# Low projections: the sums of the pooled tokens go to GpSimd, and the pooled low part goes behind q's low parts

## The diff under test

The nine window sums of a chunk move from DVE to GpSimd, three behind each `xl`. DVE no longer begins a chunk with the sums. Its subtraction for `pl` moves from ahead of `rest` of unit 1 to behind `rest` of unit 5, the last of q.

```diff
-    POOLED_AT = 1
+    POOLED_AT = 6
...
             def window_sums(s, ct):
                 base = (WN - 1) * (CT * s + ct)
                 view = xn[:, ct, :].rearrange("p (i w) -> p i w", i=WN)
                 for i in range(1, WN):
                     if i == 1:
 
-                        dve.wait_ge(xn_done, CT * s + ct + 1)
+                        pool.wait_ge(xn_done, CT * s + ct + 1)
                         if s > 0:
-                            dve.wait_ge(pl_done, s)
+                            pool.wait_ge(pl_done, s)
                     else:
 
-                        dve.wait_ge(summed, base + i - 1)
+                        pool.wait_ge(summed, base + i - 1)
                     first = view[:, 0] if i == 1 else pool4[:, ct, :]
-                    nc.vector.tensor_tensor(pool4[:, ct, :], first, view[:, i], ALU.add).then_inc(summed, 1)
+                    nc.gpsimd.tensor_tensor(pool4[:, ct, :], first, view[:, i], ALU.add).then_inc(summed, 1)
...
+            with pool.If(roles["gpsimd"] == LOW):
                 for s in range(CHUNKS):
                     for ct in range(CT):
                         low_part(s, ct)
+                        window_sums(s, ct)
...
                 for s in range(CHUNKS):
-                    for ct in range(CT):
-                        window_sums(s, ct)
                     for n in LOW_UNITS:
                         if n in AHEAD_AT and s + 1 < CHUNKS:
                             normalise(s + 1, AHEAD_AT.index(n))
-                        if n == POOLED_AT:
+                        rest(s, n)
+                        if n == POOLED_AT - 1:
                             pooled_low(s)
-                        rest(s, n)
```

More of the change, by code:

```diff
@@ L715, in low_part, with window_sums @@
                 nc.gpsimd.tensor_tensor(xl[:, s % 2, ct, :], xn[:, ct, :], xh[:, s % 2, ct, :], ALU.subtract).then_inc(xl_done, 1)
+            def window_sums(s, ct):
+                base = (WN - 1) * (CT * s + ct)
+                view = xn[:, ct, :].rearrange("p (i w) -> p i w", i=WN)
+                for i in range(1, WN):
+                    if i == 1:
+                        pool.wait_ge(xn_done, CT * s + ct + 1)
+                        if s > 0:
+                            pool.wait_ge(pl_done, s)
+                    else:
+                        pool.wait_ge(summed, base + i - 1)
+                    first = view[:, 0] if i == 1 else pool4[:, ct, :]
+                    nc.gpsimd.tensor_tensor(pool4[:, ct, :], first, view[:, i], ALU.add).then_inc(summed, 1)
             with pool.If(roles["gpsimd"] == LOW):
@@ L733, in normalise @@
                 normalise_piece(nc, xn[:, ct, :], x_ring[:, s % 2, ct, :], mean_rstd, ct, IMW).then_inc(xn_done, 1)
[L735 to L739, removed]
-                        dve.wait_ge(xn_done, CT * s + ct + 1)
-                        if s > 0:
-                            dve.wait_ge(pl_done, s)
-                    else:
-                        dve.wait_ge(summed, base + i - 1)
-                    first = view[:, 0] if i == 1 else pool4[:, ct, :]
-                    nc.vector.tensor_tensor(pool4[:, ct, :], first, view[:, i], ALU.add).then_inc(summed, 1)
             def pooled_low(s):
```

## The computation

```python
def _lofi(x, Wl_q, Wl_kv, Wl_proj, bl_proj):
    q = (x.reshape(Bx, N, C) @ Wl_q).reshape(Bx, N, L_HEADS, HEAD_DIM).transpose(0, 2, 1, 3)
    xp = x.reshape(Bx, Hx // WS, WS, Wx // WS, WS, C).mean(axis=(2, 4))     # pooled tokens
    kv = (xp.reshape(Bx, M, C) @ Wl_kv).reshape(Bx, M, 2, L_HEADS, HEAD_DIM)
    ...
    attn = jax.nn.softmax(jnp.einsum('bhnd,bhmd->bhnm', q, k) * SCALE, axis=-1)
    out = jnp.einsum('bhnm,bhmd->bhnd', attn, v)
    ...
    return out @ Wl_proj + bl_proj
...
x = x + L0(_gn(x))     # _hifi and _lofi, concatenated
x = x + L1(_gn(x))     # displaced depthwise convolution
```

## Where the time went without the edit

| | |
|---|---|
| time, median of 3 runs | 1860.92 us (1813.28 to 1878.58) |
| profiled execution, its own time | 1817.95 us |
| span of its slowest core (core 0, low) | 1816.2 us |
| spans of the low cores 0, 2, 4, 6 | 1816.2, 1804.5, 1812.5, 1812.5 us |
| spans of the high cores 1, 3, 5, 7 | 577.2, 578.6, 578.4, 580.0 us |
| granted TensorE clock, core 0 | 0.955 |
| busy over the span: PE, DVE, ACT, POOL | 1613.6, 1485.6, 1151.7, 1393.5 us |
| busy between 122 and 146 us: PE, DVE, ACT, POOL | 18.94, 19.34, 9.85, 10.07 us of 24.00 |
| first and last start of a matmul into the projections' PSUM ring | 84.1 and 220.1 us |

### Profiler output for the unedited kernel

One profiled execution on the slowest core, in us unless ns is written; L12 is line 12 of the kernel. 1 busy time (PEld: TensorE's weight loads), 2 busy tenths in 40 slices (PEclk: granted clock), 3 DMA queues, 4 the chain that ended last, 5 costly groups with the idle time before them and its releaser, 6 DMA issues. The chain is left out here.

```text
span 1816.2 us, 28501 instructions; the slowest of 8 cores (577.2 to 1816.2 us)
## 1 busy us (share of the span) xinstructions
PE 1613.6 (89%) x10762; PEld 632.8 (35%) x10762; DVE 1485.6 (82%) x2195; ACT 1151.7 (63%) x2196; POOL 1393.5 (77%) x678
## 2 busy tenths in 40 slices
PE   0187769999999999999999999999999999998468
PEld 0154413333333333333333333333333333332147
DVE  7788688888888898898998898998888998980184
ACT  1244305667777777777777777777777777767452
POOL 3244203789998999988999999999899999889530
PEclk9998857999999999999999999999999999999788
DMA  9645315889999999999999999999999999999586
GB/s 294 220 143 170 86 35 105 181 170 192 199 200 203 197 199 198 202 198 198 201 199 196 201 207 200 199 198 195 205 201 200 201 195 195 207 200 191 119 239 149
DMA packets 110315, 339.99 MB, mean 187 GB/s; under 512 B 48602, under 2 KB 55546, under 8 KB 108922
## 3 DMA queue, kind: packets, MB, share of 16 engines
q0 software_dynamic: 46224, 252.47, 71.3%
q1 hardware_dynamic: 63722, 84.74, 16.2%
q10 hardware_dynamic: 224, 0.88, 0.1%
HBM read 59.72 MB, written 25.88 MB: 47 GB/s over the span
## 5 line engine op out<-in xcount | busy, mean ns | idle before, releaser
L1213 DVE TENSOR_REDUCE part_max<-max_ps 128x1 f32<-128x512 f32 (+2 forms) x1620 | 1184.9, 790 | 151.2 <-PE max_ps L1021 149.4
L1096 ACT ACTIVATE probs<-score_ps 128x512 f32<-128x512 f32 x1944 | 1000.7, 607 | 377.1 <-PE score_ps L1034 370.4
L1153 POOL TENSOR_TENSOR prob_sum<-prob_sum,probs 128x1536 f32<-128x1536 f32 x249 | 1008.2, 4049 | 6.3 <-DMA probs<-probs 6.0
L1021 PE MATMUL max_ps<-k_ring,q_ring 96*128 96x512 f16 (+1 forms) x2160 | 650.6, 369 | 33.3 <-DVE part_max L1213 14.9
L1034 PE MATMUL score_ps<-q_ring,k_ring 98*128 98x512 f16 x1944 | 650.0, 385 | 11.8 <-ACT probs L1096 5.7
L1138 POOL DMA_DIRECT2D probs<-probs x321 | 424.3, 1337 | 125.1 <-PE out_ps L1045 111.3
L1045 PE MATMUL out_ps<-probs,v_ring 128*32 128x384 f32 x5184 | 489.8, 496 | 0.0
L1034 PEld LDWEIGHTS score_ps<-q_ring,k_ring 98*128 98x128 f16 x1944 | 187.6, 97 | 507.7 <-ACT probs L1096 328.7
L1021 PEld LDWEIGHTS max_ps<-k_ring,q_ring 96*128 96x128 f16 x2160 | 209.1, 99 | 224.9 <-DVE part_max L1213 37.9
L1045 PEld LDWEIGHTS out_ps<-probs,v_ring 128*32 128x32 f32 x5184 | 136.1, 109 | 218.2 <-issue 144.8
L1153 POOL TENSOR_TENSOR prob_sum<-probs 128x1536 f32<-128x1536 f32 x36 | 125.0, 3473 | 49.2 <-issue 49.1
(11 more groups left out here) (139 smaller groups left out, 764.4 us busy)
## 6 DMA issues: line engine op xcount, KB each, us to landing
probs<-probs POOLq DMA_DIRECT2D x321, 768.0 KB, 8.4
pieces<-x SPq DMA_DIRECT2D x9, 1536.0 KB, 20.8
x_ring<-x SPq DMA_DIRECT2D x18, 768.0 KB, 7.6
q_ring<-q_parts SPq DMA_DIRECT2D x108, 96.0 KB, 6.3
q_parts<-q_st SPq DMA_DIRECT2D x24, 288.0 KB, 3.1
attention_out<-o_norm SPq DMA_DIRECT2D x36, 192.0 KB
att_late<-attention_out SPq DMA_DIRECT2D x4, 1152.0 KB, 18.1
xb<-x_mine SPq DMA_DIRECT2D x6, 576.0 KB, 20.5
```

The lines of the kernel that those rows point to most:

```text
L1021: last = nc.tensor.matmul(max_ps[:, b, to:to + n], q_ring[0:3 * D, t % SLOTS, qb * LANES:(qb + 1) * LANES], k_ring[0:3 * D, t // CHUNKS % ...
L1096: nc.scalar.activation(probs[:, kb % RING, at:at + BANK], score_ps[:, n % SCORE_BANKS, :], ACT.Exp, scale=SCALE).then_inc(drained, 1)
L1153: nc.gpsimd.tensor_tensor(whole, first, slot(t, 2 * pair), ALU.add).then_inc(adds_done, 1)
L1213: nc.vector.tensor_reduce(out, src, AX.X, ALU.max).then_inc(last_read if ends_tile(g) else max_read, 1)
```

## Measured

New time over old: 1.0193, so slower.

| | before | after |
|---|---|---|
| time, median (lowest to highest) | 1837.48 us (1813.28 to 1878.58) | 1851.41 us (1850.69 to 1906.35) |
| profiled execution, span of its slowest core | 1816.2 us (core 0) | 1848.9 us (core 6) |
| ratio after / before | | 1.0193, 95% interval 1.0172 to 1.0215 |
| chunk of the low projections, core 6 (from one third low half to the next) | 23.55 us once settled, the first 23.15 us | 28.50 to 29.99 us, mean 29.28 us |
| first low half to last matmul of the projections, core 6 | 73.3 to 218.7 us | 76.5 to 261.5 us |

The medians contain executions in which one die was disturbed and ran some per cent longer; the ratio leaves them out. With it the change costs 0.0193 x 1814 = 35 us (the two lowest times of before are 1813.28 and 1814.04 us). The prediction's +10 us (half a per cent) had the direction, not the size.

What follows compares the result with a forecast made beforehand. A loop of waits through one buffer of xn bounds the low projections: 8.28 us leave, 9.9 us enter, so 1.6 us a chunk, 8 us over five loops, plus some 2 us at the end: +10 us, 1870 us, from 1818 to 1890.

Steps and rivals of the forecast that it cites:

- The prediction's +10 us: Whole kernel: 8 us over five loops plus some 2 us in the last chunk; half a per cent, no change at 2%.
- the loop: Low projections: no engine is full; a loop of waits through one buffer of xn sets the pace, 23.55 us a chunk.
- what a sum costs: GpSimd in the low projections: 1.1 us a sum, estimated between 0.87 us and 1628 ns; nine bring 9.9 us into the loop.
- The product from which the forecast took its upper bound: GpSimd's product of the same size as a sum, 1628 ns; upper end of the estimate for a sum.
- the place of the pooled low part: Behind q's last rest: its 1.34 us leave the loop; TensorE's wait costs some 2 us more in the last chunk.
- what left the loop: Low projections' chunk: 4.94 us before the pooled copy, 1.34 us of pooled low part, 2.00 us of GpSimd idling; 8.28 us.
- The rival of the prediction: Low projections: sums of 1.63 us, GpSimd and DVE holding each other up; chunk some 8 us longer, about 1905 us; slower 0.08.

## Looking back

### Why the prediction missed the size

**The measured cause.** The change costs 35 us (ratio 1.0193) because the low projections run in one loop through a single buffer of the normalised tokens, and GpSimd's nine sums came into that loop, together with a new wait for a late pooled low part (DVE's subtraction behind ScalarE's pooled copy of the sums). A chunk of 1536 tokens, one round of the loop, grew from 23.55 to 29.28 us on average. GpSimd's part of it, from the start of the first to the end of the third low half (a low half is its subtraction for one of the three tiles), grew from 11.63 to 18.75 us: six sums of 1.03 us behind the first two low halves, 3.10 us of standing still, less the 2.00 us of idle time that had been there. With the pooled low part back at its old place, the sums still on GpSimd, the kernel took 1.0099 times the time before, about 18 us more; so the sums by themselves are half of the loss, and the late place on top of them is the other 17 us. With the pooled low part alone moved and the sums on DVE it took 1.0061 times, about 11 us, by another way: there DVE's own next sums came late.

**Luck: the time.** The measured 1851.41 us lies inside the predicted 1818 to 1890 us. But the forecast of 1870 us was +10 us on a median of 1860.92 us, and with one more run that median is 1837.48 us. The start was too high and the growth too small, and the two errors partly cancelled.

**Right: the loop, and what a sum costs.** The prediction said that no engine is full in this stage and that a loop of waits sets its pace; that GpSimd's work comes into the loop one operation behind the other; and that a sum costs some 1.1 us. A sum took 0.99 us and started every 1.03 us. (The product from which the forecast took its upper bound, 1.63 us on average, ran from 0.99 to 1.71 us: its mean hid that the fastest cost what the sum does.) With one sum of three left the low halves and the sums between them took 11.97 us instead of 16.15 us, and the kernel 0.9942 times the time before instead of 1.0099. The Trainium skill, "GPSIMD Engine Reference", Engine selection, puts an elementwise operation with two inputs at about twice DVE's time on GpSimd. The trace agrees: 0.99 us against 0.55 us of the same add on DVE before.

**Wrong: the place of the pooled low part.** The prediction let its 1.34 us leave the loop and charged 2 us for it once, in the last chunk, where TensorE waits; that end took 4.5 us more. It also overlooked one of the waits in the diff: the first sum of a chunk waits until the pooled low part of the chunk before has read the one buffer of sums. As long as DVE made both, in that order, this wait was free. Across two engines it showed as 3.10 us a loop on GpSimd, ended by DVE's pooled low part, 15.5 us in five loops. With two buffers of the sums the wait was gone and the ratio fell from 1.0193 to 1.0133; some 1.5 us a chunk came back as longer sums of the first tile.

**Wrong: what left the loop.** The 4.94 us between the third low half and ScalarE's pooled copy did fall to 3.1 us, but the stretch up to the next first low half went only from 11.93 to about 10.5 us, where the prediction's terms give 11.93 - 4.94 - 1.34 + 3.3 = 8.95 us. While DVE made its sums, TensorE had made the first units of q (its blocks of matmuls) unseen; now ScalarE waits for the second of them, 0.9 to 2.4 us in the changed kernel. TensorE starts them at the lower of its two clock levels (granted clock 0.50), after 5.5 to 7.1 us of idle time. It did that before too (a first matmul of 0.63 us behind 5.06 us of idle time), but under DVE's sums. That these units fill the stretch was shown by normalising the next chunk's first tile ahead of them: with the pooled low part early, the stretch fell from 11.2 to 6.2 us and the ratio from 1.0099 to 1.0033.

**Left out: the first chunk.** The sum went over five loops and the end. In the first chunk the sums behind two low halves also stand ahead of TensorE's start: from the first low half to the first matmul it was 10.0 us before and 15.9 us after on core 6. At the other end, from the start of the last low half to the last matmul, 21.5 us became 25.9 us, where 2 us more were expected. On that core the stage is 39.6 us longer (145.4 to 185.0 us): some 29 us in the five loops, 6 us in the first chunk and 4.5 us at the end. The stage also began 3.2 us later, and the attention took 1407.5 us from first to last score instead of 1414.1 us, so that the core's span is 36.4 us longer; no run was made to find out why.

**The rival of the prediction.** It was a time some 2% longer through a sum of 1.63 us and through GpSimd and DVE holding each other up. The growth came close to it, but a sum did not cost that, and in the loops of the changed kernel the holding up is small: only the first low half of a chunk, which runs beside DVE, takes 3.32 instead of 3.09 us. It does show where the order lets the two engines meet: with two buffers the first three sums took 4.6 us instead of 3.1 us, and with the first tile sooner a low half took 4.41 us. The Trainium skill, "SBUF — State Buffer", Who interferes with whom, says that the two engines share a pair of ports, that a tensor_scalar on DVE can run in a mode that takes this pair, and that whoever comes second is then blocked for the other's whole instruction. The trace of the kernel before agrees: a normalising, which is such an instruction, of 0.67 us took up to 3.46 us beside a low half of 3.1 us.

### What to carry to other kernels

Where two engines hand one buffer to and fro, count every wait that crosses engines after the move: a wait between two operations of one engine is free as long as their order stands, and can become time once they lie on two (here 3.10 us a loop). When a piece of work leaves a loop, look for what ran beside it (here TensorE's first units), since that can be what ends the stretch next. And an engine that is less than half busy in a stage (GpSimd, 10.07 of 24 us before) can still be the one whose every operation stands in the loop; read the loop, not the share.

### What was not expected of the hardware

Less time on GpSimd gave back more than itself: with the pooled low part at its old place and one sum of three, the shortest chunks fell from 27.33 to 20.24 us, 4.2 us of it in the low halves and sums and 2.9 us in the stretch behind, where TensorE then began the chunk with a granted clock of 1.00 instead of 0.50. With three sums it had stood idle for 7.43 us ahead of that, with one for 3.25 us. But other chunks of the same core, of 21.8 and 23.1 us, began at the lower level behind the same 3.25 us of idle time; what decides between the two is not shown. And the late pooled low part, moved alone with the sums on DVE, cost 11 us: it stopped TensorE for 6.85 us ahead of k, and k's matmuls then took 0.52 us at the median instead of 0.33 us.
